# High and low parts of the expert weights made in the first stage and kept in DRAM, in a fused convolution and mixture-of-experts kernel

## The edit

In stage A the raw `w1` and `w3` come in as twelve pieces of 512 columns, two in each of the iterations of pairs 1 to 6. ScalarE copies each piece to its high part, VectorE subtracts to get the low part, and SyncE stores both in a DRAM tensor and then reads the next piece. In stage B the low parts are read back where the raw weights were read before, the high part of `w1` once the last filter product is made, the high part of `w3` once the last spectral sum is made. The copies and subtractions at the end of stage B are gone, and `w2` is read behind the loads of the first eight tiles.

```diff
+PIECE = 512
+PIECES = E * HID // PIECE
+        w_dram = nc.dram_tensor("w_dram", (2, 2, P, E * HID), F32).ap()
-        w1_raw, w3_raw = star_area[:, 0:E * HID], star_area[:, HALF_STAR:HALF_STAR + E * HID]
+        w_raw = [shared[:, NF * MED * 5 + k * PIECE:NF * MED * 5 + (k + 1) * PIECE] for k in range(2)]
+        w_high = [shared[:, NF * MED * 5 + (2 + k) * PIECE:NF * MED * 5 + (3 + k) * PIECE] for k in range(2)]
@@ SyncE, start: behind the images, ahead of the tables and routing weights
+            def load_piece(n):
+                w, cols = piece_cols(n)
+                sp.dma_start(w_raw[n % 2], io[("w1", "w3")[w]][:, cols]).then_inc(S[f"raw_in{n % 2}"], 16)
+            def store_piece(n):
+                w, cols = piece_cols(n)
+                sp.wait_ge(S["split_hi"], n + 1)
+                sp.dma_start(w_dram[w, 0, :, cols], w_high[n % 2]).then_inc(S[f"split_out{n % 2}"], 16)
+                sp.wait_ge(S["split_lo"], n + 1)
+                sp.dma_start(w_dram[w, 1, :, cols], w_raw[n % 2]).then_inc(S[f"split_out{n % 2}"], 16)
+            for n in range(2):
+                load_piece(n)
@@ SyncE, behind the tables and routing weights
+            for n in range(2 * PIECES):
+                store_piece(n)
+                if n + 2 < 2 * PIECES:
+                    sp.wait_ge(S[f"split_out{n % 2}"], 32 * (n // 2 + 1))
+                    load_piece(n + 2)
@@ SyncE, stage B
                 if i == 6:
                     sp.wait_ge(S["b_u"], 12)
-                    sp.dma_start(w1_raw, io["w1"]).then_inc(S["w1_in"], 16)
-                    sp.dma_start(w3_raw, io["w3"]).then_inc(S["w3_in"], 16)
+                    for b in range(2):
+                        sp.wait_ge(S[f"split_out{b}"], 32 * PIECES)
+                    for w, at in ((0, 0), (1, HALF_STAR)):
+                        sp.dma_start(w_lo[:, at:at + E * HID].bitcast(F32), w_dram[w, 1]).then_inc(S["w_lo_in"], 16)
+            sp.wait_ge(S["b_w"], 6 * PAIRS)
+            sp.dma_start(w1_hl[0].bitcast(F32), w_dram[0, 0]).then_inc(S["w_hi_in"], 16)
...
-            sp.wait_ge(S["b_cross"], 2 * PAIRS)
-            sp.dma_start(w2s, io["w2"]).then_inc(S["w2_in"], 16)
+            sp.wait_ge(S["b_y"], 2 * PAIRS)
+            sp.dma_start(w3_hl[0].bitcast(F32), w_dram[1, 0]).then_inc(S["w_hi_in"], 16)
             first_of_round(0)
             sp.wait_ge(S["b_vt"], 2 * PAIRS)
             for j in range(BUFS):
                 load(j)
+            sp.dma_start(w2s, io["w2"]).then_inc(S["w2_in"], 16)
@@ ScalarE, stage A: called behind the star square, ahead of the wait for the convolution
+            def split_high(i):
+                for k in range(2):
+                    act.wait_ge(S[f"raw_in{k}"], i * 16)
+                    act.activation(w_high[k].bitcast(F32R), w_raw[k], ACT.Copy).then_inc(S["split_hi"], 1)
+                if not first(i) and not last(i, PAIRS):
+                    split_high(i)
@@ ScalarE, stage B
-            def weight_high(n):
-                act.wait_ge(S[("w1_in", "w3_in")[n]], 16)
...
-                act.activation((w1_hl, w3_hl)[n][0], (w1_raw, w3_raw)[n], ACT.Copy).then_inc(S["w_hi"], 1)
@@ TensorE, start of the expert stage
-            pe.wait_ge(S["w_hi"], 2)
-            pe.wait_ge(S["w_lo"], 2)
+            pe.wait_ge(S["w_hi_in"], 32)
+            pe.wait_ge(S["w_lo_in"], 32)
@@ VectorE, stage A: called behind the star scale, ahead of the row sums
+            def split_low(i):
+                for k in range(2):
+                    dve.wait_ge(S["split_hi"], i * 2 + k - 1)
+                    dve.tensor_tensor(w_raw[k].bitcast(F32R), w_raw[k], w_high[k], ALU.subtract).then_inc(S["split_lo"], 1)
@@ VectorE, stage B (called twice in the last pair)
-            def weight_low(n):
-                dve.wait_ge(S["w_hi"], n + 1)
-                for c in range(0, E * HID, 512):
-                    cols = slice(c, c + 512)
-                    op = dve.tensor_tensor((w1_hl, w3_hl)[n][1][:, cols], (w1_raw, w3_raw)[n][:, cols],
-                                           (w1_hl, w3_hl)[n][0][:, cols].bitcast(F32), ALU.subtract)
-                op.then_inc(S["w_lo"], 1)
```

More of the change, by code:

```diff
@@ L356, in metaformer @@
         S = {n: ctx.enter_context(nc.semaphore(n)) for n in (
-            "ident_in consts_in tab_in x_in0 x_in1 x_in2 x_in3 route_in w1_in w3_in w2_in w_hi w_lo pad_zero coef_zero mhalf_set coef_ps "
+            "ident_in consts_in tab_in x_in0 x_in1 x_in2 x_in3 route_in raw_in0 raw_in1 split_hi split_lo split_out0 split_out1 w2_in w_hi_in w_lo_in pad_zero coef_zero mhalf_set coef_ps "
             "coef_hi coef_lo coef_in a_stats a_aggr a_eps a_rstd a_norm a_tr a_xl wp_in wp_hi wp_lo a_xc a_xp a_pw a_conv a_rw1 a_relu_s "
@@ L443, in _, with piece_cols @@
                     .then_inc(S[f"x_in{c}"], 16)
+            def piece_cols(n):
+                return n // PIECES, slice(n % PIECES * PIECE, (n % PIECES + 1) * PIECE)
+            def load_piece(n):
[9 more added lines that the diff above has]
+                load_piece(n)
             for dst, name in ((inv, "inv"), (wp2, "wp2"), (route_b, "route_b"),
@@ L805, in phase_b @@
                     spatial(i + 1)
-                if i == PAIRS - 1:
-                    weight_high(1)
                 if i >= 2:
@@ L810, in phase_b @@
                 branch_copy(i, u, 0)
-                if i == PAIRS - 2:
-                    weight_high(0)
                 branch_copy(i, u, 1)
@@ L1217, in phase_a @@
                     star_scale(PAIRS - 2)
+                if not first(i) and not last(i, PAIRS):
+                    split_low(i)
                 dve.wait_ge(S["a_relu_s"], i + 1)
@@ L1495, in phase_b @@
                     filter_products(i + 1, 1 - u, 1)
-                if i == PAIRS - 1:
-                    weight_low(0)
                 if i >= 2:
                     logit_copy(i - 2, u)
-                if i == PAIRS - 1:
-                    weight_low(1)
                 if i in (3, 5):
```

## What the kernel has to compute

```python
x = x + _L0_conv_ref(_ln_c(x), ...)        # two routing branches, 2-D FFT filter, 1x1 projections
t = _to_tokens(x)
t = t + _L0_ffn_ref(_ln_t(t), gate_w, w1, w3, w2)

def _L0_ffn_ref(x, gate_w, w1, w3, w2):
    gate_logits = xf @ gate_w.T
    weights, indices = jax.lax.top_k(gate_logits, TOP_K)      # TOP_K = 2
    weights = jax.nn.softmax(weights, axis=-1)
    combine = jnp.zeros((N, E)).at[jnp.arange(N)[:, None], indices].add(weights)
    for e in range(E):
        h = jax.nn.silu(xf @ w1[e].T) * (xf @ w3[e].T)
        y = h @ w2[e].T
        out = out + combine[:, e:e + 1] * y
```

## Where the time went without the edit

| | before |
|---|---|
| median of 3 runs | 381.22 us |
| lowest to highest | 379.19 to 381.61 us |
| span of the profiled execution | 379.3 us |
| granted TensorE clock over the span | 0.951 |
| TensorE busy | 320.2 us (84%) |
| TensorE busy, 180 to 200 us | 9.25 us, granted clock 0.71 |
| TensorE busy, 220 to 240 us | 18.76 us, granted clock 1.00 |
| share of the chain that ended last | PE 66%, DVE 10%, POOL 8%, DMA 7% |

### Its profile

One profiled execution on the slowest core, in us unless ns is written; L12 is line 12 of the kernel. 1 busy time (PEld: TensorE's weight loads), 2 busy tenths in 40 slices (PEclk: granted clock), 3 DMA queues, 4 the chain that ended last, 5 costly groups with the idle time before them and its releaser, 6 DMA issues.

```text
span 379.3 us, 7340 instructions
## 1 busy us (share of the span) xinstructions
PE 320.2 (84%) x2167; PEld 269.6 (71%) x2167; DVE 236.4 (62%) x729; ACT 170.8 (45%) x347; POOL 226.0 (60%) x257
## 2 busy tenths in 40 slices
PE   1799999996189999889529999988999999999930
PEld 0566666622058887768418989988999999999920
DVE  2487666445265469998937678786645445456844
ACT  2355554422122444328305544445544555447833
POOL 3477444130295863888887467257777777764650
PEclk9999999999589999999958999999999999999975
DMA  7991000003622324905032313133432232328425
GB/s 213 311 219 47 3 0 0 2 1 76 150 56 57 73 56 153 295 31 194 30 84 62 90 49 100 47 84 92 114 91 85 78 87 84 91 71 300 175 102 194
DMA packets 26074, 38.38 MB, mean 101 GB/s; under 512 B 5508, under 2 KB 16280, under 8 KB 25512
## 3 DMA queue, kind: packets, MB, share of 16 engines
q1 hardware_dynamic: 20408, 28.64, 27.2%
q0 software_dynamic: 4320, 8.92, 7.1%
q10 hardware_dynamic: 1312, 0.40, 0.4%
HBM read 22.16 MB, written 12.60 MB: 92 GB/s over the span
## 4 chain that ended last, share of the span: by engine, by line
PE 66%; DVE 10%; POOL 8%; DMA 7%; issue 4%; ACT 2%; SPq 1%; ACTq 0%; POOLq 0%; DVEq 0%
PE psum L1130 18%; PE psum L1114 11%; PE psum L916 9%; PE psum L1107 5%; POOL xs_dram L653 4%; PE psum L905 3%; PE psum L1010 3%; PE psum L896 3%; PE psum L983 3%; POOL shared L638 2%; PE psum L1099 2%; DMA T<-in_x 2%; PE psum L1022 2%; PE psum L928 1%; DMA xs_dram<-images,idx_dispatch 1%
## 5 line engine op out<-in xcount | busy, mean ns | idle before, releaser
L683 POOL DMA_INDIRECT y_dram<-spec,idx_scatter x71 | 69.4, 977 | 29.4 <-issue 17.7
L653 POOL DMA_INDIRECT xs_dram<-images,idx_dispatch x64 | 67.1, 1049 | 32.6 <-issue 18.2
L1130 PE MATMUL psum<-RS,xgt_hl 128*128 x142 | 51.7, 364 | 5.1 <-DVE shared L1537 4.4
L832 ACT ACTIVATE shared<-psum 128x384 f32<-128x384 f32 x71 | 34.3, 488 | 42.9 <-PE psum L1130 42.8
L1537 DVE TENSOR_TENSOR shared<-shared,psum 128x384 f32<-128x384 f32 x71 | 38.0, 552 | 21.3 <-ACT shared L832 20.9
L1130 PE MATMUL psum<-w_hi,xgt_hl 128*128 x142 | 48.6, 342 | 0.0
L1130 PE MATMUL psum<-w_lo,xgt_hl 128*128 x142 | 37.5, 345 | 0.0
L1543 DVE COPY spec<-psum 128x256 f32<-128x256 f32 (+1 forms) x36 | 15.1, 420 | 32.3 <-PE psum L1099 28.4
L580 POOL TENSOR_TENSOR buf<-star 128x512 f32<-128x512 f32 (+1 forms) x8 | 10.2, 1269 | 41.7 <-DVE star L1193 41.7
L983 PE MATMUL psum<-RS,coef 128*128 128x512 f32 x48 | 20.8, 509 | 14.9 <-DMA RS<-r_dram 11.7
L916 PE MATMUL psum<-xp_s,sp 128*64 128x256 f32 x288 | 32.9, 381 | 0.0
(11 more groups left out here) (203 smaller groups left out, 676.5 us busy)
## 6 DMA issues: line engine op xcount, KB each, us to landing
shared<-xs_dram SPq DMA_DIRECT2D x71, 65.0 KB, 1.9
star<-in_w SPq DMA_DIRECT2D x2, 1536.0 KB, 9.0
rw<-spec SPq DMA_DIRECT2D x8, 256.0 KB, 3.6
turned_b<-spec SPq DMA_DIRECT2D x8, 256.0 KB, 4.1
images<-y_dram SPq DMA_DIRECT2D x8, 256.0 KB, 4.5
out<-T SPq DMA_DIRECT2D x8, 256.0 KB, 2.0
spec<-in_w SPq DMA_DIRECT2D x1, 1536.0 KB, 6.4
shared<-in_sp_even SPq DMA_DIRECT2D x1, 1280.0 KB, 14.2
```

Of the source, the lines that this page charges most:

```text
L653: pool.indirect_dma_start(xs_dram, bass.IndirectOffsetOnAxis(ap=idx_dispatch[:, b, k, t:t + 1], axis=0), XR[:, 2 * b + t // 4, t % 4, :], ...
L683: pool.indirect_dma_start(y_dram, bass.IndirectOffsetOnAxis(ap=idx_scatter[:, j:j + 1], axis=0), yo[:, b * P:b * P + P], None).then_inc(S[ ...
L832: act.activation(silu[j % 2], p_h1[j % 2][:, 0:HID], ACT.Silu).then_inc(S["f_silu"], 1)
L1130: mm = pe.matmul(h[:, 0:HID], xgt[j // 2 % 2][xs][:, j % 2 * P:j % 2 * P + P], w_hl[ws][:, cols], start=(n == 0), stop=(n == 2))
```

## On the chip

Change in run time: +1.9%.

| | before | after |
|---|---|---|
| median | 381.42 us (379.19 to 381.86) | 388.06 us (386.52 to 389.76) |
| ratio to before, 95% interval | | 1.0188 (1.0155 to 1.0221) |
| span of the profiled execution | 379.3 us | 387.2 us |
| start of the convolution of pair 7 (end of stage A) | 73.75 us | 83.93 us |
| end of the sixteenth dispatch on GpSimd | 190.32 us | 195.84 us |

The kernel became 1.9% slower. By these marks the trace lost 10.2 us in stage A, got 4.7 us of it back by the sixteenth dispatch, and lost 2.4 us more in the expert stage (181.0 us from its first product to the end before, 183.4 after). Most of that last part goes with a lower granted clock of TensorE, at the start of the stage (0.73 instead of 0.81 over its first 10 us) and at a wait that is shown further on.

What follows compares the result with a forecast made beforehand. TensorE was taken to bound the expert stage, with GpSimd's dispatches setting the pace at the end of stage B. 381.2 - 5.0 (dispatches) - 1.0 (slow start) + 1.5 (stage A) = 376.7 us, between 373.0 and 380.8 us.

Steps and rivals of the forecast that it cites:

- The copies and subtractions fit by duration into the gaps of 2.5 us: Stage A: VectorE's two subtractions a pair, 2 x 0.61 us, fit a 2.57 us gap; ScalarE's two copies fit 2.52 us.
- 0.3 us for each of five pairs, 1.5 us in all, early pieces stuck behind the first loads included: Stage A: added cost if VectorE goes before GpSimd's folds, so nothing waits long; 1.5 us in all.
- The two dispatches go back to 0.96 us: End of stage B: without VectorE's subtractions, dispatches of 3.51 and 3.41 us fall to 0.96; expert stage starts 5.0 us earlier.
- 1 us more for a shorter slow start: Start of the expert stage: TensorE idles less before it, so its low-clock start is shorter; gain 1 us.
- The reads of the high parts and the later w2 end no wait: Stage B and expert stage: w3's high part lands near 183 us, w2 near 201 us, both before they are needed.
- The named way to the other side: Stage A: GpSimd's folds go first in every pair, stores and reads come late; 8 us longer, 383.2 us total.
- the 6 us at the end of stage B: End of stage B into the expert stage: 5.0 us from shorter dispatches plus 1.0 us from a shorter slow start.

Runs made afterwards that it cites:

- the stage B part of the change alone: Changed kernel without pieces, copies or subtractions; one DRAM copy of w1 read in place of all four parts: 379.58 us, ratio 0.9976.

## Looking back

### Why the prediction was wrong

The forecast was 376.7 us, faster by 1.2%; the kernel took 388.06 us against 381.42, slower by 1.9%.

**Main cause: the exchange of weight pieces in the first stage waits on DMA round trips through only two buffers.** In the changed kernel the first stores are issued at 25.8 and 27.4 us into SyncE's queue, behind 3.3 MB of routing weights and pad rows that nothing needs before 79 us. They land at 35.2 us; only then is the next piece read into the first buffer. The second buffer's stores are issued behind that, and the fourth piece is in hand at 42.1 us. ScalarE, which works in order, waits for it ahead of the convolution's output, so TensorE idles 5.54 us and then runs at a granted clock of 0.59. Pair 2 takes 17.0 us instead of 9.0, and pair 6, whose own work is shorter, 8.5 instead of 7.2, without a backlog ahead. With four buffers for each part instead of two and everything else kept, the first stores landed just as late, the pairs took 9.12 and 7.16 us, and the kernel took 379.04 us. With all the splitting kept but no stores, and a copy of `w1` read in stage B in place of the parts, it took 378.76 us. With the large reads moved in between the exchanges, the wait went with them, to pairs 3, 4 and 6, and the kernel took 402.12 us.

Point by point:

- **The copies and subtractions fit by duration into the gaps of 2.5 us: right.** In the changed kernel pairs 3 to 5 start 9.01 us apart, as before. VectorE's two subtractions and GpSimd's folds do stretch each other (2.36 us for two subtractions, not 1.2) and still end in time.
- **0.3 us for each of five pairs, 1.5 us in all, early pieces stuck behind the first loads included: the step that failed.** The charge was made for the engines' time; the backlog was named and given no sum, and the round trip from store to next piece was left out. The measured term is 10.2 us in the trace, 8.0 of it in pair 2 and 1.3 in pair 6, and 9.0 us between the medians with two and with four buffers. The trace of the kernel before allowed an estimate: there the last of the large reads, the pad rows, is issued at 12.1 us and lands 19.4 us later, at 31.5. Behind it stand the first piece's stores, and behind these in turn the read of the third piece, the second piece's stores and the read of the fourth, while ScalarE is done with its square of pair 2, where it would take both pieces, at 33.8 us.
- **The two dispatches go back to 0.96 us: right in the trace of the changed kernel (0.96 and 0.96), but the worth of it, 5.0 us, was mis-sized.** The hold-up, the two indirect DMAs of GpSimd held back beside VectorE's subtractions, was read off one execution. Of four profiles of the unchanged kernel two have it (3.5 and 3.4 us) and two have not (1.1 and 1.5 us, 0.95 and 1.07 us), with the same subtractions running beside them. Where it is there, the expert stage starts 3 to 4 us later. With the subtractions alone taken away, and the low parts replaced by raw weights, the kernel took 379.48 us beside 379.83; with the stage B part of the change alone 379.58 beside 380.21. Both intervals contain no change.
- **1 us more for a shorter slow start: wrong in its sign, as far as the traces show.** In the first 6 us of the expert stage the granted clock was 0.68 and 0.67 in the two profiles of the unchanged kernel with the hold-up, and 0.62 and 0.56 in the two without. It was 0.54 in the changed kernel, where single products still took 0.52 us at 208.6 us, 4.8 us in; before, they were down to 0.33 us 4.4 us in. And at a wait of 2.5 us some 59 us into the stage, TensorE's clock fell in the two profiles without the hold-up (twelve products in 3.77 us in one) and in the changed kernel (3.52 us), and did not in those with it (2.38 us): 1.1 to 1.4 us.
- **The reads of the high parts and the later w2 end no wait: right.** No wait of TensorE ends on them in the changed kernel. In the stage B part alone, the sixteenth dispatch landed 3.2 us after its end and not 1.3; the high parts were being read then, but the cause was not isolated.
- **The named way to the other side, 383.2 us, had a first stage 8 us longer, out of VectorE and GpSimd excluding each other in every pair, with late stores and reads in addition.** The size was near, by another mechanism: the late exchange alone does it, in pairs 2 and 6 and not in every pair. And that sum still took off the 6 us at the end of stage B.

The sum as measured: 9.0 us lost in the first stage by the two buffers, against 1.5 charged, and about 1 us gained net by all the rest (379.04 us with four buffers beside 379.83 for the unchanged kernel, ratio 0.9960, 0.9936 to 0.9985), against the 6.0 forecast for the end of stage B. From the unchanged kernel's 379.8 to 380.2 us in its later runs that gives about 388 us; its 381.42 beside the change is the median of four executions. How often the hold-up occurs in the unchanged kernel is known from four profiles only.

The Trainium skill (SBUF — State Buffer, section "SBUF: two separate sides") says that a VectorE operation with two SBUF inputs and a GpSimd operation that reads SBUF share a pair of ports, that the first to start holds it for its whole instruction, and that the other waits. These subtractions have two SBUF inputs. The profiles agree in which engines meet. But each hold-up, 2.5 us, is longer than one subtraction of 0.61 us. Each long dispatch ended 0.8 us after the sixth subtraction of a set, the first of them while the second set ran on, and it struck in two of four executions. That this lock is the cause is not shown by any run here.

### What to carry to other kernels

Work that fits into an engine's gap by its duration is free only if its data are there: for a ring of buffers, add up store, landing, next read and landing, together with all that is queued ahead on the same DMA queue, and compare it with the time from one use of the buffer to the next. An engine that works in order turns one late piece into a wait of all that stands behind it. So give the ring enough buffers to cover the round trip (four instead of two here). Spreading the large reads between the exchanges made it worse here (402.12 us); keeping them out until the exchanges are over was not run. And before a stall in one profile is written into a sum, look whether other profiles of the same kernel have it.

### What the runs showed of the hardware

- A read of 1280 KB into 64 partitions, issued right behind a 256 KB piece, landed after 10.4 us and 1024 KB after 8.9 us, while 1536 KB into 128 partitions took 6.4 us: 126 and 118 GB/s to 246. The Trainium skill (SBUF — State Buffer, section "Door 1: The DMA port swizzle") says that 64 partitions reach only half of the ports; these numbers go the same way. They do not isolate it: stores of 512 KB were under way beside each of the two, and the DMA engines moved 202 and 204 GB/s in all meanwhile, to 257 in the third.
- In the changed kernel the two halves are issued one behind the other and land 3.0 us apart. In the kernel with the large reads moved each holds up an exchange of its own, and with the pad rows three pairs lose 21.1 us together. That is why it was slower than the change itself.
- The same two indirect DMAs on GpSimd took 0.95 to 1.5 us or 3.4 to 3.5 us beside the same subtractions of VectorE, from one execution of one program to the next.
- Behind idle times of 2.45 to 2.48 us at the same place of the program the granted clock of TensorE stayed at 1.00 in some executions and fell in others, to 0.65 in one, a difference of 1.0 to 1.4 us over twelve products. Two executions of one unchanged program differ in it.
